# Moving the chunk scan and the row norms of a delta-rule layer from VectorE to ScalarE, with the corrections summed in PSUM

**Profile.** How to read it: one execution, slowest core, us unless ns; L and a number is a source line. 1 busy time by engine, 2 the same in 40 slices (tenths; PEclk the granted TensorE clock), 3 DMA queues, 4 the chain that set the end, 5 groups by cost and what they waited for, 6 DMA issues and landing times. The chain is left out here.

```text
span 1887.0 us, 22830 instructions
## 1 busy us (share of the span) xinstructions
PE 1651.2 (88%) x8588; PEld 1106.1 (59%) x8588; DVE 1015.0 (54%) x2271; ACT 543.3 (29%) x1180; POOL 731.7 (39%) x883
## 2 busy tenths in 40 slices
PE   4389988897989898987449999999999999999997
PEld 2265746565666656574327666677576655666664
DVE  3788898989898998884631101111113333434431
ACT  3261616162533526131211122111212222222221
POOL 1238585766666675831032333432332111011100
PEclk9689899999999899979669999999999999999999
DMA  3110110111111111100422233331331000000000
GB/s 110 28 30 15 26 43 15 51 24 29 45 29 46 28 34 23 41 13 23 145 89 41 63 81 84 89 80 27 84 56 12 1 23 23 23 23 23 12 12 11
DMA packets 108317, 77.98 MB, mean 41 GB/s; under 512 B 57384, under 2 KB 101424, under 8 KB 108208
## 3 DMA queue, kind: packets, MB, share of 16 engines
q1 hardware_dynamic: 95920, 59.74, 11.2%
q0 software_dynamic: 12288, 16.79, 5.3%
HBM read 51.34 MB, written 25.17 MB: 41 GB/s over the span
## 5 line engine op out<-in xcount | busy, mean ns | idle before, releaser
L383 DVE SCALAR_TENSOR_TENSOR a_firT<-a_v_ch,a_fir_lw,a_firT 128x511 f32<-128x511 f32 (+14 forms) x480 | 362.6, 820 | 0.0
L1546 DVE TENSOR_SCALAR ex_ye<-ps,gT 128x256 f32<-128x256 f32 x64 | 30.9, 483 | 389.8 <-PE ps L1911 389.8
L1911 PE MATMUL ps<-ex_w,ex_mid 128*128 128x256 f32 x1024 | 224.0, 379 | 0.0
L1898 PE MATMUL ps<-ex_gx,ex_w 128*128 128x512 f32 x512 | 222.3, 594 | 0.0
L1911 PEld LDWEIGHTS ps<-ex_w,ex_mid 128*128 128x128 f32 x1024 | 193.9, 190 | 29.8 <-issue 4.3
L1731 POOL DMA_INDIRECT acc_dram<-ex_ye,idxT x64 | 100.2, 1566 | 278.6 <-DVE ex_ye L1546 278.4
L1794 ACT ACTIVATE ex_mid<-ps 128x512 f32<-128x512 f32 x128 | 76.4, 597 | 381.6 <-PE ps L1898 381.6
L1898 PEld LDWEIGHTS ps<-ex_gx,ex_w 128*128 128x128 f32 x512 | 97.4, 191 | 118.5 <-issue 118.2
L718 POOL TENSOR_TENSOR a_prod<-a_Yp,a_spare 128x126 f32<-128x126 f32 (+22 forms) x217 | 119.5, 551 | 110.0 <-DMA a_Yp<-y_dram 94.4
L1112 PE MATMUL ps<-a_firT,a_w_f 128*128 128x512 f32 x256 | 125.6, 614 | 20.3 <-DVE a_firT L383 20.3
L720 POOL TENSOR_TENSOR a_spare<-a_spare,a_prod 128x126 f32<-128x126 f32 (+22 forms) x217 | 114.4, 527 | 17.0
(11 more groups left out here) (279 smaller groups left out, 2981.0 us busy)
## 6 DMA issues: line engine op xcount, KB each, us to landing
ex_w<-in_L_ffn_w SPq DMA_DIRECT2D x16, 1024.0 KB, 8.9
a_xa<-in_L_attn_hidden_states SPq DMA_DIRECT2D x8, 512.0 KB, 4.1
a_xr<-in_L_attn_hidden_states SPq DMA_DIRECT2D x8, 512.0 KB, 4.7
a_Yp<-y_dram SPq DMA_DIRECT2D x16, 256.0 KB, 3.8
acc_dram<-a_xr SPq DMA_DIRECT2D x8, 512.0 KB, 2.9
xn_dram<-a_gxn SPq DMA_DIRECT2D x8, 512.0 KB, 3.2
l_xw<-acc_dram SPq DMA_DIRECT2D x8, 512.0 KB, 3.9
out<-l_xw SPq DMA_DIRECT2D x8, 512.0 KB, 2.9
```

Source lines behind the costliest of these rows:

```text
L383: nc.vector.scalar_tensor_tensor(out[:, kind, c, s:], v, w[:, c, n - 1 - s:n - s], out[:, kind, c, s:], ALU.mult, ALU.add).then_inc(fir_st ...
L1898: ins = mm(ps[:, up_bank(e, half, f), :], w1[j][:, c, f * P:(f + 1) * P], gx[j][:, c, half * 512:(half + 1) * 512], start=c == 0, stop=c = ...
L1911: ins = mm(dn_slot(n), mid[half][:, f, (n % 4) * CAP:(n % 4 + 1) * CAP], w2[j][:, f, :], start=f == 0, stop=f == FB - 1)
```

**Old kernel.**

- time, median of 3 runs: 1895.71 us (1893.21 to 1897.57)
- the profiled execution's own time, and its span: 1888.8 us, 1887.0 us
- busy: TensorE, its weight loads, VectorE, ScalarE, GpSimd: 1651.2, 1106.1, 1015.0, 543.3, 731.7 us
- where the first layer's pipeline lies in the span: about 80 to 870 us
- one stage in the steady state (the first softmax step starts at 389.15 and at 491.98 us): 102.8 us

**Reference program.**

```python
x = x + attn0(layernorm(x)); x = x + moe(layernorm(x)); x = x + attn1(layernorm(x)); x = x + ffn(x)
# attn0, for each of 4 heads of 64 channels:
q, k, v = silu(causal_conv(x @ W, 4 taps)); beta = sigmoid(x @ W_b)
u, w = att @ v, att @ kb          # att: a triangular inverse per chunk
def step(S, (q_i, k_i, u_i, w_i)):          # the scan over chunks
    u_adj = u_i - w_i @ S
    o_i = q_i @ S + local @ u_adj
    return S + k_i.T @ u_adj, o_i
fir_s, fir_l = causal_conv(v, 3 taps), causal_conv(v, 31 taps)
hid = gelu(concat([x, fir_s, fir_l, delta_out]) @ W_fuse1 + b_fuse1)
logits = hid @ W_fuse2 + b_fuse2            # weights of the mix
o = mix(fir_s, fir_l, delta_out, v); out = rmsnorm(o) @ W_o
```

**Modification.** ScalarE takes over the four kinds of scan steps that VectorE had: it copies u out of PSUM, copies the two diagonal blocks of S (the rest of S is set to zero once), and scales the output head by head. The correction is added by TensorE, which makes u for a chunk in a PSUM bank and lets the product with S accumulate on it; so u and w are now separate matmuls of 64 columns. ScalarE applies both row norms, with an offset mean times rstd that GpSimd makes. In the fusion layer the long filter's products come last. Of the filter's 68 taps VectorE now runs 24 early, 15 in `join` and 29 at the start of `main`; the norm of k is had sooner in `join`.

```diff
-FIR_EARLY = 20
+FIR_EARLY = 24
+FIR_JOIN = 15
 # VectorE
-            def norm_rows(b):
...
-            def route_rows(e):
...
-            def scan_u(d, t):
-                dve.wait_ge(ws_ps, d * 3 + t)
-                dve.wait_ge(u_in, d * 4 + 4)
-                nc.vector.tensor_tensor(uadj[:, t, :], bank(0, 0, D), uadj[:, t, :], ALU.add).then_inc(u_ready, 1)
-
-            def scan(d, t):
...
                 if b is not None:
                     kq_sums(b, 0)
+                    kq_sums(b, 1)
                     conv(b, 5)
-                    kq_sums(b, 1)
                 if e is not None:
                     o_norm(e, 0)
+                if b is not None:
+                    scales(b)
+                if e is not None:
                     o_sums(e, 1)
+                rest_of(4)
+                if e is not None:
+                    o_norm(e, 1)
+                if b is not None:
+                    masked_loc(b, 0)
+                rest_of(4)
+                if e is not None:
+                    add_out(e, 0)
+                if b is not None:
+                    masked_loc(b, 1)
                 rest_of(3)
...
             def main(b, d, e, nxt):
...
-                if d is not None:
-                    scan(d, 0)
-                    last(5)
-                    scan_u(d, 1)
-                    last(5)
-                    scan(d, 1)
...
+                if d is not None:
+                    fir(d, FIR_EARLY + FIR_JOIN, NFIR)
                 if b == 0:
                     solve_first()
-                more(FIR_EARLY)
+                if b is not None:
+                    fir(b, 0, FIR_EARLY)
 # GpSimd
             def norm_pow(b):
                 pool.wait_ge(mean_ready, b * MERGE + MERGE)
                 pool.tensor_tensor(rstd[:], var[:, 0, :], mhalf[:, 0:NT], ALU.pow).then_inc(rstd_ready, 1)
+                pool.wait_ge(rstd_ready, 2 * b + 1)
+                pool.tensor_tensor(off[:], mean[:], rstd[:], ALU.mult).then_inc(rstd_ready, 1)
 # ScalarE
+            def u_out(d, t):
+                act.wait_ge(u_ps, d * 4 + t + 1)
+                nc.scalar.activation(uadj[:, t, :], bank(0 if t else 7, 0, D), ACT.Copy).then_inc(u_ready, 1)
+
+            def s_out(d, t):
+
+                act.wait_ge(s_ps, d * 3 + t + 1)
+                for a in range(2):
+                    q = slice(64 * a, 64 * a + 64)
+                    ins = nc.scalar.activation(S[q, t % 2, :, 64 * a:64 * a + 64], ps[q, 6, 0:D].rearrange("p (a c) -> p a c", a=DB)[:, :, 64 * a:64 * a + 64], ACT.Copy)
+                ins.then_inc(s_ready, 1)
+
+            def d_out(d, t, e):
+                act.wait_ge(o_ps, d * 4 + t + 1)
...
+                for h in range(H):
+                    at = h * DK
+                    ins = nc.scalar.activation(d_tok[:, t, at:at + DK], bank(1, at, at + DK), ACT.Copy, scale=rs[d % 2][:, t, H + h:H + h + 1])
+                ins.then_inc(d_ready, 1)
...
+            def norm_rows(b):
+                act.wait_ge(rstd_ready, 2 * b + 2)
+                need(act, xT_ps, b * 2)
+                for t in range(NT):
+                    nc.scalar.activation(xn[:, t, :], xa[:, t, :], ACT.Identity, bias=off[:, t:t + 1], scale=rstd[:, t:t + 1]).then_inc(xn_ready, 1)
...
             def main(b, d, e, nxt):
                 if d is not None:
...
+                    u_out(d, 0)
+                    s_out(d, 0)
+                    d_out(d, 0, e)
+                    u_out(d, 1)
...
 # TensorE
-            def u_w(d, t):
...
-                for h in range(H):
-                    ins = mm(bank(6 + t % 2, h * P, (h + 1) * P), TT[:, t * H + h, 0:P], vk[:, t, h, :, :].rearrange("p k c -> p (k c)"), start=True, stop=True)
-                ins.then_inc(uw_ps, 1)
+                for t in (2 * g, 2 * g + 1):
+                    for h in range(H):
+                        at = t % 2 * D + h * DK
+                        ins = mm(bank(6 + g, at, at + DK), TT[:, t * H + h, 0:P], vk[:, t, h, 1, :], start=True, stop=True)
+                ins.then_inc(w_ps, 1)
...
+            def u_of(d, t, e):
...
+                for h in range(H):
+                    at = h * DK
+                    ins = mm(bank(0 if t else 7, at, at + DK), TT[:, t * H + h, 0:P], vk[:, t, h, 0, :], start=h == 0, stop=t == 0, skip_group_check=True)
...
+            def u_less(d, t):
 
                 pe.wait_ge(s_ready, d * 3 + t)
...
+                    ins = mm(bank(0, at, at + P), nwT[:, t, hb, :], S[:, (t - 1) % 2, hb, :], start=False, stop=True, skip_group_check=True)
+                ins.then_inc(u_ps, 1)
...
             def main(b, d, e, nxt):
                 if d is not None:
...
+                    pe.wait_ge(wT_ready, d * 2 + 2)
+                    u_of(d, 0, e)
                     hidden(d, 1, 0, 2)
-                    scan_ws(d, 1)
+                    scan_s(d, 0)
...
+                    pe.wait_ge(dT_ready, d * 4 + 4)
+                    hidden(d, 0, 6, 8)
+                    hidden(d, 1, 6, 8)
...
+                if d is not None:
                     pe.wait_ge(fir_step, (d + 1) * NFIR)
-                    hidden(d, 0, 4, 6)
...
+                    hidden(d, 0, 4, 6).then_inc(hid_ps, 1)
+                    hidden(d, 1, 4, 6).then_inc(hid_ps, 1)
                 if e is not None:
                     route_scores(e)
                 if d is not None:
+                    hidden(d, 2, 4, 6).then_inc(hid_ps, 1)
+                    hidden(d, 3, 4, 6).then_inc(hid_ps, 1)
```

More of the change, by code:

```diff
@@ L165, in attention0 @@
         T11 = spare[0:64].rearrange("p (n c) -> p n c", c=64)
-        w_tok = [sb(f"w_tok{j}", [P, D]) for j in range(2)]
-        nwT = [sb(f"nwT{t}", [P, DB, P]) for t in range(NT)]
+        nwT = sb("nwT", [P, NT, DB, P])
         uadj = sb("uadj", [P, NT, D])
-        S = [sb("S", [P, DB, P]), w_tok[1][:].rearrange("p (a c) -> p a c", a=DB)]
+        S = sb("S", [P, 2, DB, P])
         d_tok = sb("d_tok", [P, NT, D])
@@ L203, in attention0 @@
             sem(n) for n in ("t11_ps", "t11_ready", "z64_ps", "z64_ready", "t64_ps", "t64_ready"))
-        uw_ps, w_ready, u_in, wT_ps, wT_ready = sem("uw_ps"), sem("w_ready"), sem("u_in"), sem("wT_ps"), sem("wT_ready")
-        ws_ps, u_ready, o_ps, d_ready, s_ps, s_ready, dT_ps, dT_ready = (
-            sem(n) for n in ("ws_ps", "u_ready", "o_ps", "d_ready", "s_ps", "s_ready", "dT_ps", "dT_ready"))
+        w_ps, w_ready, wT_ps, wT_ready = sem("w_ps"), sem("w_ready"), sem("wT_ps"), sem("wT_ready")
+        u_ps, u_ready, o_ps, d_ready, s_ps, s_ready, dT_ps, dT_ready = (
+            sem(n) for n in ("u_ps", "u_ready", "o_ps", "d_ready", "s_ps", "s_ready", "dT_ps", "dT_ready"))
         fir_step, hid_ps, hid_ready, lg_ps = sem("fir_step"), sem("hid_ps"), sem("hid_ready"), sem("lg_ps")
@@ L348, in norm_stats @@
                 dve.wait_ge(stat_done, b * NT + NT)
-                merge_stats(nc, dve, stats, mean, var, mean_ready, b)
-            def norm_rows(b):
[L352 to L357, removed]
+                merge_stats(nc, dve, stats, mean, var, mean_ready, b, half=-0.5)
             def conv(b, m):
@@ L499, in route_stats @@
                 dve.wait_ge(g_stat, e * NT + NT)
-                merge_stats(nc, dve, g_stats, g_mean, g_var, g_mean_ready, e)
-            def route_rows(e):
[L503 to L509, removed]
+                merge_stats(nc, dve, g_stats, g_mean, g_var, g_mean_ready, e, half=-0.5)
             def route_scores(e):
@@ L618, in main @@
             def main(b, d, e, nxt):
[L619 to L630, removed]
-                if d is not None:
-                    scan(d, 0)
-                    last(5)
-                    scan_u(d, 1)
-                    last(5)
-                    scan(d, 1)
[L638 to L647, removed]
-                if d is not None:
-                    scan(d, 3)
+                if d is not None:
+                    fir(d, FIR_EARLY + FIR_JOIN, NFIR)
                 if b == 0:
                     solve_first()
-                more(FIR_EARLY)
+                if b is not None:
+                    fir(b, 0, FIR_EARLY)
                 if e is not None:
@@ L697, in route_pow @@
                 pool.tensor_tensor(g_rstd[:], g_var[:, 0, :], mhalf[:, 0:NT], ALU.pow).then_inc(g_rstd_ready, 1)
+                pool.wait_ge(g_rstd_ready, 2 * e + 1)
+                pool.tensor_tensor(g_off[:], g_mean[:], g_rstd[:], ALU.mult).then_inc(g_rstd_ready, 1)
             def solve(b, e):
@@ L722, in vk_of @@
             def vk_of(b):
[L724 removed]
+                need(pool, u_ps, b * 4)
                 pool.wait_ge(ns_ready, 2 * b + 2)
@@ L745, in join @@
                 if b is not None:
-                    kq_pow(b, 0)
-                    kq_pow(b, 1)
+                    k_pow(b, 0)
+                    k_pow(b, 1)
+                    q_pow(b)
                 if e is not None:
@@ L835, in wT_out, with w_out @@
-            def wT_out(d, t):
-                act.wait_ge(wT_ps, d * 4 + t + 1)
```

(187 more changed lines are left out.)

64 lines of the change are left out of this document (23 added, 41 removed).

**Estimate beforehand.** VectorE set the first layer's pace; TensorE would become the bound, a stage falling 6.5 - 4.1 - 1 + 2 = 3.4 us. Over eight stages that is 27 us, giving 1868 us, between 1835 and 1902.

**Outcome.** Change in run time: +2.2%.

| | before | after |
|---|---|---|
| time, median | 1895.18 us (4 runs) | 1937.61 us (4 runs, 1930.68 to 1939.88) |
| span of the profiled execution | 1887.0 us | 1937.8 us |
| busy: TensorE, VectorE, ScalarE, GpSimd | 1651.2, 1015.0, 543.3, 731.7 us | 1712.9, 975.1, 618.3, 753.1 us |
| from the first to the last 32-column product of the solve | 95.3 to 804.4 us | 98.3 to 851.2 us |

Slower: ratio 1.0217, 95% interval 1.0187 to 1.0248, so clear of noise, though not clearly by more than 2%. One of the ten runs of the last experiment (2955 us, at a granted clock of 0.55) was in the chip's slow state and is left out of its median. Of the 50.8 us by which the span grew, 43.8 lie between the first and the last 32-column product of the solve, that is in the first layer's pipeline.

What follows compares the result with a forecast made beforehand.

Steps and rivals of the forecast that it cites:

- VectorE sheds some 8 us a stage, TensorE becomes the bound: First layer: eight row-norm and ten scan passes leave VectorE, some 8 us per 102.8 us stage; TensorE then sets the pace.
- Waits of 6.5 us before the scan and the long filter go: TensorE's waits on VectorE, 3.77 us for the residual sum and 2.76 for the long filter, should mostly go.
- Separate u and w cost 4.1 us: TensorE makes u and w apart; 64 columns take as long as 128, so 32 more records cost 4.1 us a stage.
- A stage of 99.4 us: First layer's stage of 102.8 us falls by 6.5 - 4.1 - 1 + 2 = 3.4 us.
- 7.5 net: TensorE's waits per stage: 6.5 us gone, 1 us new at scan hand-overs to ScalarE, about 2 us back elsewhere.
- The strongest way to the other side, the scan's chain through ScalarE: TensorE waits 2 us at each of four chunks, 4.1 us unhidden; stage grows 2.5 us, 1916 us; slower overall 0.17.

Runs made afterwards that it cites:

- the last experiment: Changed kernel with VectorE's last v convolution put back ahead of the second pair of key and query sums: 1897.24 us (9 runs), 1.0018 of the kernel before.

**Why the prediction was wrong.**

**The cause of the 42 us.** The stage of the first layer became a closed chain across four units. TensorE multiplies the inverse blocks, its products lead to the Gram matrix Y of the next sequence, GpSimd solves that for the next inverse blocks, and they come back by DMA for TensorE's next products. In the stages read this ring took 92.8 us before, in a stage of 102.8, and so cost nothing; after the change it took 110.2 us and was the stage. It is shown from several sides: with the product for Y put ahead of half of the w products, the same instructions, the kernel took 1897.6 us, 40 us less; with eight of the solve's 31 steps cut it took 1875.5 us, 62 us less, while the same cut gave the kernel before only 7 us; and with one line of VectorE's order undone it took 1897.2 us, again 40 us less.

**What lengthened it.** In the stages read 11.1 of the 17.4 us lie between the products and Y, 5.9 in the solve (8.5 and 6.4 us in the mean of the six steady stages, in which the stage grew by 6.4, since the slack was lost first). Of the first part 10.5 us (6.9 in the mean) go with one line: the second key and query sums were put ahead of the last v convolution on VectorE, so TensorE's wait for v grew from 0.46 to 1.85 us, in the middle of `join`, the first part of a stage, and behind it TensorE ran at its lower clock level (granted clock 0.50); the w products took 7.09 us instead of 3.79, and what followed, the Gram product for Y among it, took 2.08 us instead of 1.16. That line is not enough by itself: with the filter's taps split over the stage as before (ten fewer beside the solve, ten more in `join`) and the line as changed, TensorE waited the same 1.85 us, the w products took 3.79 to 4.13 us, and the leg to Y was 39.0 us. Of the 5.9 us in the solve, 3.1 go with ten more filter taps on VectorE beside it: with ten taps left out the solve took 43.3 us and the kernel 1907.8 us. Two new products for the norm offsets take 0.38 us each inside the solve. Of the remaining two microseconds 1.4 are in the solve's own steps (33.5 us before, 34.9 with the split put back, by the sum of their times), without a shown cause.

**Why either alone is nearly enough.** The ring only counts above TensorE's own stage of about 99 us (91.8 us busy and 7.3 of other waits, where nothing waits for the blocks). With the split of the taps put back alone the kernel took 1884.0 us, 0.55% faster than before: the ring fell to 97.7 us, by 3.2 in the solve and by 9.0 in the leg to Y, where the clock stayed high. With the one line put back the kernel took 1897.2 us. The first leg can be won back only once, so the two gains should overlap; both together were not run.

Point by point:

- *VectorE sheds some 8 us a stage, TensorE becomes the bound.* The first half is right in direction: VectorE was busy 93.0 us of the stage before and 89.0 after, 4 us less and not 8. The second is the step that failed: the limit was neither engine but the ring, which the sum left out; it took 110.2 us where 99.4 were forecast. I read the kernel before by which waits TensorE had, and once the pipeline was full TensorE had none for the inverse blocks, as they lay ready 10 us early. A slack of 10 us is not seen in a list of waits.
- *Waits of 6.5 us before the scan and the long filter go.* Right: from the scan to the end of the stage TensorE waits 0.56 us.
- *Separate u and w cost 4.1 us.* Right in size at full clock: w 3.79 and u four times about 1.0 us, against 4.1 us together before, so 3.7 us more. What I missed is where they went: all w products now stand ahead of the Gram product that Y needs. Half of them put behind it gave 40 us.
- *A stage of 99.4 us.* As a sum for TensorE it came out, with some luck: with the taps' split put back the steady stage is 99.06 us, but TensorE's waits fell by 6.0 us (13.3 to 7.3) where 7.5 net were forecast, and its work grew by 2.3 (89.5 to 91.8) where 4.1 were. The whole kernel gained only 11 us by it, as the first stages still wait for the inverse blocks and what lies behind the pipeline's last solve product is some 5 us longer.
- *The strongest way to the other side, the scan's chain through ScalarE.* It did not happen: TensorE's waits from the scan on are one of 0.56 us. (By its own terms, 6.5 and 2 us saved against 4.1 and 8 lost, it comes to 3.6 us a stage and 1924 us, not to 2.5 and 1916.) The measured 1937.6 us came by another way. The tap split and the order of the sums were in the diff and got no price.

What stays open: why the clock stays low behind the wait for v in some stages and not in others. With the taps' split put back that wait was the same 1.85 us, and the w products yet ran in 3.8 to 4.1 us; with the solve cut short they took 7.09 us in some stages, though TensorE had nothing to wait for at the blocks. In the changed kernel itself one of six steady stages, with the same wait, ran them in 4.11 us. So that the wait brings the clock down is an argument from the order in the traces; what is shown is that both went with the one line.

**What to carry to other kernels.**

In a software pipeline, follow each product round to its own next input and add up the legs over all engines and transfers; where that sum is near the stage, work moved off the busiest engine can land in the ring, and a list of waits will not show it while there is slack. Order within an engine is priced by who waits for it next: here two reductions, 1.3 us together, put ahead of a convolution cost 40 us of the whole, in a ring without slack. Work that VectorE and GpSimd do side by side is priced in pairs: moving VectorE's taps beside the solve slowed the solve.

**What the runs showed of the hardware.**

The solve on GpSimd runs slower beside VectorE's taps: its step of 100 columns takes 0.41 and 0.38 us where no tap runs and 0.72 and 0.69 us beside them, as the solve's lines show with the split of the taps put back and in the changed kernel:
```profile
447.86 0.41 POOL L670 TENSOR_TENSOR a_prod<-a_Yp,a_spare 128x100 f32<-128x100 f32 x1
448.34 0.38 POOL L672 TENSOR_TENSOR a_spare<-a_spare,a_prod 128x100 f32<-128x100 f32 x1
```
```profile
477.76 0.72 POOL L670 TENSOR_TENSOR a_prod<-a_Yp,a_spare 128x100 f32<-128x100 f32 x1
478.56 0.69 POOL L672 TENSOR_TENSOR a_spare<-a_spare,a_prod 128x100 f32<-128x100 f32 x1
```
The taps pay too: four take 2.68 us in `join` (0.67 each), the 29 beside the solve 22.24 us (0.77 each). The Trainium skill (SBUF — State Buffer, "Who interferes with whom") says that a VectorE instruction with two SBUF inputs, as each tap is, contends with a GpSimd instruction that reads SBUF; the trace agrees, with these numbers.

A wait of 1.4 us more on TensorE went with 3.3 us more in the w products (7.09 and 3.79 us), by the granted clock: 0.50, the lower of its two levels of 1.2 and 2.4 GHz, against 1.00 with the line of order put back. It did not do so in every stage (4.11 us in one of six). Four matmuls added into the wait for the inverse blocks, overwritten at once, made the whole kernel 21 us faster. The Trainium skill (TensorE: Matmul & The Clock Gate, "HAM oscillation — how this bites in real kernels") describes waits for DMA between groups of matmuls after which the array starts again at the low clock; the eight projection records behind the wait of 3.38 us, in 6.63 us, agree, and so do the 3.70 us behind a wait cut to 0.22 us. In other stages of that kernel with the added matmuls, waits of 1.09 to 2.39 us were followed by 5.38 to 6.60 us, and one of 1.57 us by 3.70, so the length of the last wait alone does not decide it here.
